# P V of an attention step issued as two pieces of 256 queries

**Profile.** One profiled execution on the slowest core, in us unless ns is written; L12 is line 12 of the kernel. 1 busy time (PEld: TensorE's weight loads), 2 busy tenths in 40 slices (PEclk: granted clock), 3 DMA queues, 4 the chain that ended last, 5 costly groups with the idle time before them and its releaser, 6 DMA issues. The chain is left out here.

```text
span 2177.3 us, 37712 instructions
## 1 busy us (share of the span) xinstructions
PE 2067.2 (95%) x10928; PEld 973.4 (45%) x10928; DVE 1656.5 (76%) x2591; ACT 1305.3 (60%) x2516; POOL 196.6 (9%) x414
## 2 busy tenths in 40 slices
PE   7999999999999999799999889999999999999897
PEld 4543333333333333588888443333333333333254
DVE  5358888888888885478778568888888888789153
ACT  2307777777777777433332217777777777677554
POOL 2100000000000000132232100000000000000055
PEclk9959999999999999999999978999999999999557
DMA  8611111121112110000000241111112111110001
GB/s 282 221 31 30 31 37 30 41 40 31 36 30 50 30 30 1 1 1 0 0 0 1 102 114 31 37 31 37 30 30 51 30 38 30 30 37 16 1 20 58
DMA packets 59402, 91.32 MB, mean 42 GB/s; under 512 B 13353, under 2 KB 28338, under 8 KB 59314
## 3 DMA queue, kind: packets, MB, share of 16 engines
q1 hardware_dynamic: 58354, 89.50, 17.0%
q10 hardware_dynamic: 960, 0.85, 0.1%
HBM read 59.37 MB, written 29.88 MB: 41 GB/s over the span
## 5 line engine op out<-in xcount | busy, mean ns | idle before, releaser
L830 DVE TENSOR_REDUCE minus_max<-psum 128x1 f32<-128x1024 f32 x1024 | 1207.0, 1219 | 183.7 <-PE psum L691 183.5
L803 ACT ACTIVATE scratch<-psum 128x512 f32<-128x512 f32 x2048 | 1067.8, 604 | 417.8 <-PE psum L737 406.5
L737 PE MATMUL psum<-q_stack,k_stack 50*128 50x512 f32 x2048 | 807.0, 475 | 21.8 <-ACT scratch L803 21.2
L691 PE MATMUL psum<-k_stack,q_stack 48*128 48x512 f32 x2048 | 694.3, 451 | 39.5 <-DVE minus_max L830 22.8
L720 PE MATMUL psum<-scratch,v_group 128*32 128x512 f32 x4096 | 566.2, 626 | 4.2
L691 PEld LDWEIGHTS psum<-k_stack,q_stack 48*128 48x128 f32 x2048 | 323.9, 194 | 521.3 <-DVE minus_max L830 416.8
L737 PEld LDWEIGHTS psum<-q_stack,k_stack 50*128 50x128 f32 x2048 | 342.3, 189 | 218.0 <-ACT scratch L803 200.5
L992 PE MATMUL psum<-expert_w_sb,scratch 128*128 128x256 f32 x1024 | 236.2, 382 | 0.1
L992 PEld LDWEIGHTS psum<-expert_w_sb,scratch 128*128 128x128 f32 x1024 | 189.8, 190 | 29.1 <-DVE scratch L1223 3.3
L671 POOL COPY v_group<-v_res 128x512 f32 (+1 forms) x32 | 19.5, 614 | 1403.1 <-PE psum L720 1350.2
L720 PEld LDWEIGHTS psum<-scratch,v_group 128*32 128x32 f32 x4096 | 83.4, 109 | 140.0 <-ACT scratch L803 71.0
(11 more groups left out here) (119 smaller groups left out, 1266.6 us busy)
## 6 DMA issues: line engine op xcount, KB each, us to landing
q_stack<-q_parts SPq DMA_DIRECT2D x384, 64.0 KB, 2.2
k_stack<-k_parts SPq DMA_DIRECT2D x192, 128.0 KB, 4.2
q_parts<-scratch SPq DMA_DIRECT2D x16, 1024.0 KB, 4.2
k_parts<-scratch SPq DMA_DIRECT2D x8, 1024.0 KB, 4.4
x_res<-in_x SPq DMA_DIRECT2D x8, 512.0 KB, 7.0
q_stack<-max_parts SPq DMA_DIRECT2D x256, 4.0 KB
out<-x_res SPq DMA_DIRECT2D x8, 512.0 KB, 2.9
expert_w_sb<-in_expert_w SPq DMA_DIRECT2D x2, 1024.0 KB
```

The source lines that it names most:

```text
L691: ins = pe.matmul(m.psum[:, S_BANK + 2 * slot + kh, :], m.q_stack[rows, half_r % 4, pair, t * P:(t + 1) * P], m.k_stack[rows, half_r // 2 ...
L737: pe.matmul(m.psum[:, ST_BANK + i % ST_BANKS, :], m.k_stack[rows, r // 2 % 2, h // 2, s * P:(s + 1) * P], m.q_stack[rows, r % 4, h // 2, : ...
L803: act.activation(probs[s % P_SLOTS][:, h, :], m.psum[:, ST_BANK + i % ST_BANKS, :], ACT.Exp, scale=SCALE).then_inc(exp_done, 1)
L830: dve.tensor_reduce(minus_max[:, par, unit:unit + 1], banks, AX.XY, ALU.max, negate=True).then_inc(item_done, 1)
```

**Starting point.**

- median of 3 runs (lowest to highest): 2170.73 us (2167.47 to 2175.07)
- time of the profiled execution: 2179.29 us
- its span: 2177.3 us
- mean granted TensorE clock: 0.934 of full
- TensorE matmul, busy: 2067.2 us (95%) x10928
- VectorE, busy: 1656.5 us (76%)
- ScalarE, busy: 1305.3 us (60%)
- VectorE reductions of units (L830): 1207.0 us, 1219 ns each x1024
- ScalarE exponentials (L803): 1067.8 us, 604 ns each x2048
- P V matmuls (L720): 566.2 us, 626 ns each x4096
- score matmuls (L737): 807.0 us, 475 ns each x2048
- unit matmuls (L691): 694.3 us, 451 ns each x2048

**Computes.**

```python
q = (x @ Wq).reshape(n, s, H, DH)          # H = 16, DH = 16, s = 1024
k = (x @ Wk).reshape(n, s, H, DH)          # second layer: one k and v for all heads
v = (x @ Wv).reshape(n, s, H, DH)
attn = jnp.einsum('nqhd,nkhd->nqkh', q, k) * scale
attn = jax.nn.softmax(attn, axis=-2)       # over the keys
z = jnp.einsum('nqkh,nkhd->nqhd', attn, v)
```

**Change tried.** P V of a step is issued in two pieces, queries 0 to 255 and queries 256 to 511 of the same bank: the first behind the first unit and two score matmuls of a step, the second behind the second unit and the other two. The bank is started by the first piece of step 0 and stopped by the second piece of step 7. P V is counted as done behind the second piece.

```diff
-            def pv(J, r, s):
+            def pv(J, r, s, part):
 
                 n = PER * J + r
+                at = slice(part * HQ // 2, (part + 1) * HQ // 2)
                 pe.wait_ge(exp_done, n * (KT * HG) + HG * (s + 1))
                 if s == 0:
                     pe.wait_ge(v_ready, n // 2 + 1 if isinstance(J, int) else 2 * J + r // 2 + 1)
                     ge(pe, zt_ready, n)
                 for h in range(HG):
-                    ins = pe.matmul(m.psum[h * VW:(h + 1) * VW, PV_BANK, :], m.v_group[:, r // 2 % 2, s, h, :],
-                                    probs[s % P_SLOTS][:, h, :], start=(s == 0), stop=(s == KT - 1),
-                                    tile_position=(0, h * VW))
-                ins.then_inc(pv_done, 1)
+                    ins = pe.matmul(m.psum[h * VW:(h + 1) * VW, PV_BANK, at], m.v_group[:, r // 2 % 2, s, h, :],
+                                    probs[s % P_SLOTS][:, h, at], start=(s == 0 and part == 0),
+                                    stop=(s == KT - 1 and part == 1), tile_position=(0, h * VW))
+                if part:
+                    ins.then_inc(pv_done, 1)
...
                     for side in range(2):
                         for kh in range(2):
...
                         if units and loads and r < 0:
                             fold_step(pe, UNITS * half_r + SIDE * (s < KT // 2) + 2 * (s % QT) + side)
-                    if s >= 1 and on:
-                        pv(J, r, s - 1)
-                    if s == 0 and 0 <= r - 1 < HALVES:
-                        pv(J, r - 1, KT - 1)
+                        if s >= 1 and on:
+                            pv(J, r, s - 1, side)
+                        if s == 0 and 0 <= r - 1 < HALVES:
+                            pv(J, r - 1, KT - 1, side)
```

**Predicted.** TensorE was taken to set the pace in a cycle with ScalarE. Per half, 7 times 0.17 us gained minus 0.8 us lost nets 0.4 us; some 60 halves give 24 us, shaded to 21: 2150 us, range 2112 to 2205 us.

**After the run.** New time over old: 1.0655, so slower.

The changed kernel takes 2306.71 us, median of 4 runs (2293.22 to 2325.98). The kernel before, timed on the same chip, takes 2169.1 us. The ratio is 1.0655, with a 95% interval of 1.0546 to 1.0765: slower by 138 us, where 2150 us was forecast.

What follows compares the result with a forecast made beforehand.

Steps and rivals of the forecast that it cites:

- The step of half a P V: TensorE's attention step: half a step takes 0.34 + 0.32 + 0.57 = 1.23 us, a step 2.46 us, 0.14 to 0.21 us less.
- The wait for the copy of sums: First step of each half: P V waits for the copy of the former half's sums, 0.8 us lost per half.
- The sum over the other seven steps: Seven of a half's eight steps: each gains 0.17 us from P V issued in two pieces.
- VectorE as a limit: VectorE's two reductions leave about 0.02 us in a 2.46 us step, so 24 us gained was shaded to 21 us.
- Doubling the matmuls adds work, but it fits where TensorE waited: TensorE's step: the extra matmuls go into its wait for the exponential; no separate cost was given.
- a dearer switch between scores and P V: Rival on TensorE: 0.43 us switch per piece, step 2.68 us, about 2220 us; slower by over 0.3% had 0.27.

**Why the prediction was wrong.**

**The main cause.** P V in two pieces adds 8 weight loads and 8 matmuls to each of the 32 steps in TensorE's loop body, by the trace. With the longer body TensorE stood idle for 2.3 to 2.8 us at each of its 12 jumps back (30.4 us in all), and behind each jump the granted clock fell to half, from 2.4 to 1.2 GHz, for 10 to 51 us. Unrolling TensorE's loop, with nothing else touched, brought the time from 2306.71 to 2241.44 us, and layer 1 in the profiled executions from 790.0 to 702.3 us; unrolling ScalarE's loop too, whose own jumps stopped TensorE in layer 2, brought it to 2180.17 us, with the granted clock at 2.4 GHz through the halves of both attentions but for the last one of layer 2. That is 127 us back of the 138 us. Not all of it is the change's: unrolling TensorE's loop in the kernel before gave 11 us, and no run unrolls ScalarE's there.

That the wait is one for instructions is read from the instruction queue. It brought 116 packets more than before, nearly ten for each of the twelve jumps, spread over each turn of the loop: 50 between 262 and 812 us, where the kernel before, which jumps back as often, brought none and had no such wait. And with both pieces placed side by side at the end of the step, the old order, the twelve waits were there all the same (34.7 us). Unrolled, 111 packets came with no such wait. The Trainium skill, "Runtime: NRT & Kernel Launch", section "Instruction fetch mechanics", says that instructions are prefetched in sequence and that a taken branch to a place outside what is held costs a fetch before work goes on; the traces of the changed kernel agree, with waits of 2.3 to 2.8 us. The shorter body of the kernel before was looped over without one.

**The step of half a P V: right.** Forecast was 1.23 us for half a step and 2.46 us for a step, from 0.34 us between pairs, 0.32 us to P V and 0.57 us for half a P V. The trace has 1.23 us and 2.46 us. The exponential that the fourth score matmul of a step used to await was done in time.

**The wait for the copy of sums: right.** Forecast 0.8 us in each half; step 1 went from 2.76 to 3.55 us, and with P V of step 0 put back whole (loop unrolled) a half was 0.79 us shorter.

**The sum over the other seven steps: mis-sized.** "7 times 0.17 us" was 1.2 us; they gained 0.37 us. Four ordinary steps gained 0.15 us each, since the ordinary step was 2.61 us and not the 2.67 us of the place that was read. Step 0 lost 0.07 us. The two steps with an item in front lost 0.06 and 0.10 us: there VectorE is the limit, and TensorE only came earlier to a unit whose banks were not free (behind one item it waited 0.54 us for them, 0.28 us in the kernel before). The forecast took the most frequent step for all; it named VectorE as a limit, but took only 3 us off for it (21 us instead of 24 us). So a half became 0.41 us longer at full clock, 0.79 us minus 0.37 us by the steps, where 0.4 us less was forecast. With this alone, the kernel would have been about 25 us slower (an estimate: 62 halves of 0.41 us). With both loops unrolled its median was 13 us above that of the kernel before, but the runs overlap (2154.63 to 2193.86 us against 2151.25 to 2186.29 us), and a gain from unrolling is in it.

**The missing terms: jumps and clock.** The sum held no term for the number of instructions in a loop body, nor for the clock. "Doubling the matmuls adds work, but it fits where TensorE waited" was right for the array and wrong for the instruction stream. And the rival that was named, a dearer switch between scores and P V, was not what happened.

**The clock.** A wait alone didn't cost much clock: with both pieces at the end, a jump in layer 1 cost 5.0 us in all above halves at full clock, some 3 us of it idle. With the pieces spread over the step it cost 12.2 us, and without the copy wait 8.7 us. In layer 2 the same three kernels lost 5.6, 8.9 and 5.8 us. At 1.2 GHz the order with the pieces spread is also slower in itself: a step takes 4.32 us (twice 2.16 us), where one of the kernel before that lies wholly at 1.2 GHz takes 4.07 us (1891.37 to 1895.44):

```profile
1891.37 1.93 PE L720 MATMUL psum<-scratch,v_group 128*32 128x512 f32 x8
...
1895.44 1.86 PE L720 MATMUL psum<-scratch,v_group 128*32 128x512 f32 x8
```

Why that order stays at 1.2 GHz longer after an interruption was not settled. The copy waits account for 3.5 us of a jump's 12.2 us in layer 1, and in layer 2 for 3.1 us of 8.9 us, which leaves little there above the 5.6 us of both pieces at the end. What is left in layer 1 may lie in the more frequent turns from scores to P V, but no run here isolates that.

**What the split is worth.** With TensorE's loop unrolled and P V of step 0 left whole, the kernel took 2148.49 us (2123.15 to 2160.08), the kernel before with its loop unrolled 2159.52 us (2140.33 to 2181.79). The times overlap, but a half at full clock is told apart clearly: 21.83 us against 22.24 us. The 0.41 us are a third of the 1.2 us that was forecast for the seven split steps, once the longer body's waits and the copy wait are taken away.

**What to carry to other kernels.**

Count instructions when a change cuts work into smaller pieces inside a loop: here a body that grew cost 2.3 to 2.8 us at each jump back and far more through the clock behind it. Look for issue waits at an engine's jump back and at the packets of its instruction queue; a loop that has few turns can be unrolled instead. When an operation moves forward in an engine's order, read what it waits for in each position, and take the gain step by step over a whole period: three of the seven steps here had another limit.

**What the runs showed of the hardware.**

In the traces, a loop body of TensorE with 1,064 weight loads and matmuls was looped over without one packet of instructions for 550 us. One with 1,576 drew some nine packets in each turn, with a wait of TensorE at each jump back.

An interruption of about the same length cost very different amounts of clock: 27.37 us and then 22.45 us for two halves around a jump with P V at the end, 27.61 us and then 36.66 us with the pieces spread. The kernel before already had waits of ScalarE at its jumps in layer 2, up to 2.3 us, and lost at most 5.4 us at one; the changed kernel with TensorE's loop unrolled lost 3.0 us, then 14.3 us and 4.2 us in the three halves around one of them.

Splitting a P V by columns cost nothing where the pieces stood back to back: 1.00 us for 16 records of 256 columns, 0.99 us for 8 of 512.
